# Shared expert: finished sums copied to their own buffer and turned a unit later in another bank

## The edit

The two sums of a group are copied into a buffer of their own (the place of the narrow attention's weights) instead of the silu buffers. ScalarE makes the copies after the silu of the unit at hand and ahead of the high part of its split. TensorE no longer turns the sums right behind the sixth down product: one sum is turned in each of the next two units, between the unit's up and down matmuls, into bank 7 (banks 6 and 7 for the last group). The next group's first down product waits for the copies instead of the adds. VectorE's adds move likewise to the next two units. The expert tiles wait for the last adds at their first down product instead of at their start. The load of the narrow attention's weights moves from the start of the stage into the tiles.

```diff
@@ -331,7 +331,9 @@
         scope.close()
 
 
-        raw4 = columns(kept, "narrow_attention_weights", KT * 3 * D).take(KT * 3 * D).rearrange("p (k c) -> p k c", k=KT)
+        raw4_all = columns(kept, "narrow_attention_weights", KT * 3 * D).take(KT * 3 * D)
+        raw4 = raw4_all.rearrange("p (k c) -> p k c", k=KT)
+        e_sum = [raw4_all[:, d * GT:(d + 1) * GT] for d in range(KT)]
         scope, scope_far = ExitStack(), ExitStack()
         wr = columns(scope, "experts_split", 2 * NSH * (UW + DW) + 4 * GT, F32R)
         FREED = 3 * 2 * THIRD - KT * 3 * D
@@ -595,6 +597,10 @@
                         at += n
             return out
 
+        def sum_bank(sums, d):
+
+            return bank[6 + d if sums == NG - 1 else 7]
+
         def offset(reg, last):
             return bass.RuntimeValue.of_register_unchecked(reg, min_val=0, max_val=last)
 
@@ -860,16 +866,21 @@
                 pe.wait_ge(e_h_lo, n + 1)
                 for d in range(KT):
                     if first:
-                        pe.wait_ge(e_added, KT * (sums - 1) + d + 1)
+                        pe.wait_ge(e_copied, KT * (sums - 1) + d + 1)
                     m = matmul3(bank[d][:, :], hi[:, d * P:(d + 1) * P], lo[:, d * P:(d + 1) * P], h_hi, h_lo, first, last)
                 m.then_inc(e_down, 1)
-                if last:
-                    for d in range(KT):
-                        pe.wait_ge(e_copied, KT * sums + d + 1)
-                        for b in range(GB):
-                            m = T.transpose(bank[d][:, b * P:(b + 1) * P], e_gate[d][:, b * P:(b + 1) * P], ident[:, :])
-                        m.then_inc(e_turned, 1)
-
+
+            def turn_sum(sums, d):
+                pe.wait_ge(e_copied, KT * sums + d + 1)
+                pe.wait_ge(a_added, NSTEP)
+                pe.wait_ge(e_added, KT * sums)
+                if sums < NG - 1:
+                    pe.wait_ge(e_added, KT * sums + d)
+                for b in range(GB):
+                    m = T.transpose(sum_bank(sums, d)[:, b * P:(b + 1) * P], e_sum[d][:, b * P:(b + 1) * P], ident[:, :])
+                m.then_inc(e_turned, 1)
+
+            unturned = []
             side.finish()
             side.add(last_group())
             pe.wait_ge(v_out, NSTEP)
@@ -878,10 +889,16 @@
                 if i < NUNIT:
                     up(i)
                 side.step()
+                if unturned:
+                    turn_sum(*unturned.pop(0))
                 if i >= LAG:
                     down(i - LAG)
+                    if UNITS[i - LAG][3]:
+                        unturned += [((i - LAG) // NSH, d) for d in range(KT)]
                 side.step()
             side.finish()
+            for sums, d in unturned:
+                turn_sum(sums, d)
 
 
 
@@ -918,6 +935,7 @@
                 at = offset(places[2 * n + 1], (E - 1) * 2 * D)
                 pe.wait_ge(t_hTs, n + 1)
                 pe.wait_ge(t_outs, n - 1)
+                pe.wait_ge(e_added, KT * NG)
                 pe.wait_ge(got_down, 16 * len(down_pieces()))
                 for i in range(2):
                     m = T.matmul(bank[6 + n % 2][:, 0:D], t_hT[n % 2][0:HALF, i, :],
@@ -925,7 +943,6 @@
                 m.then_inc(t_down.sem, 1)
 
             pe.wait_ge(tables_set, 1)
-            pe.wait_ge(e_added, KT * NG)
             for s in range(NTILE + 3):
                 if s % 2 == 0 and s < NTILE:
                     fetch_places(s // 2)
@@ -1747,17 +1764,18 @@
                 dve.wait_ge(e_h_lo, n - 1)
                 V.tensor_tensor(e_hid[u], e_gate[u], bank[4 + 2 * u][:, :], ALU.mult).then_inc(e_gated, 1)
 
-            def finish(n):
-                g, sums = UNITS[n][0], n // NSH
-                for d in range(KT):
-                    dve.wait_ge(e_turned, KT * sums + d + 1)
-                    settle_x(g)
-                    for b in range(GB):
-                        xs = X[:, g * GB + b, d * P:(d + 1) * P]
-                        m = V.scalar_tensor_tensor(out=xs, in0=bank[d][:, b * P:(b + 1) * P], scalar=shared_gate[:, g * GB + b:g * GB + b + 1],
-                                                   in1=xs, op0=ALU.mult, op1=ALU.add)
-                    m.then_inc(e_added, 1)
-                    settled[g] = (e_added, KT * sums + d + 1)
+            def add_sum(sums, d):
+                g, to = SHARED[sums], sum_bank(sums, d)
+                dve.wait_ge(e_turned, KT * sums + d + 1)
+                settle_x(g)
+                for b in range(GB):
+                    xs = X[:, g * GB + b, d * P:(d + 1) * P]
+                    m = V.scalar_tensor_tensor(out=xs, in0=to[:, b * P:(b + 1) * P], scalar=shared_gate[:, g * GB + b:g * GB + b + 1],
+                                               in1=xs, op0=ALU.mult, op1=ALU.add)
+                m.then_inc(e_added, 1)
+                settled[g] = (e_added, KT * sums + d + 1)
+
+            unadded = []
 
             def combine_pick(bb, k):
                 g, c = bb // GB, bb * TOPK + k
@@ -1779,10 +1797,14 @@
                     if i >= DVE_UNIT:
                         split_hidden(i)
                 side.step()
+                if unadded:
+                    add_sum(*unadded.pop(0))
                 if i >= LAG and UNITS[i - LAG][3]:
-                    finish(i - LAG)
+                    unadded += [((i - LAG) // NSH, d) for d in range(KT)]
                 side.step()
             side.finish()
+            for sums, d in unadded:
+                add_sum(sums, d)
 
 
             def tile_channels(n):
@@ -2430,45 +2452,46 @@
                 side.step()
 
 
-            gate_busy = [(a_scores, NSTEP)] * 2
-
-            def up(n):
+            def gate(n):
                 u = n % 2
                 act.wait_ge(e_up, 2 * n + 1)
-                act.wait_ge(*gate_busy[u])
+                act.wait_ge(a_scores, NSTEP)
+                act.wait_ge(e_gated, n - 1)
                 S.activation(e_gate[u], bank[2 + u][:, :], ACT.Silu).then_inc(e_silu, 1)
-                gate_busy[u] = (e_gated, n + 1)
+
+            def split_hidden(n):
+                u = n % 2
                 act.wait_ge(e_gated, n + 1)
                 act.wait_ge(e_down, n - 1)
                 act.wait_ge(a_output, NSTEP)
                 S.copy(e_split[u][0], e_hid[u]).then_inc(e_h_hi, 1)
 
-            def finish(n):
-                sums = n // NSH
+            def copy_sums(sums):
+                act.wait_ge(fill_done, 12 * NHG * NG)
                 for d in range(KT):
-                    act.wait_ge(e_down, n + 1)
-                    act.wait_ge(*gate_busy[d])
-                    S.copy(e_gate[d], bank[d][:, :]).then_inc(e_copied, 1)
-                    gate_busy[d] = (e_turned, KT * sums + d + 1)
+                    act.wait_ge(e_down, NSH * (sums + 1))
+                    act.wait_ge(e_turned, KT * (sums - 1) + d + 1)
+                    S.copy(e_sum[d], bank[d][:, :]).then_inc(e_copied, 1)
 
             side.finish()
             side.add(last_group())
             for i in range(NUNIT + LAG):
                 if i < NUNIT:
-                    up(i)
+                    gate(i)
+                if i >= LAG and UNITS[i - LAG][3]:
+                    copy_sums((i - LAG) // NSH)
+                if i < NUNIT:
+                    split_hidden(i)
                 if i in (1, 2):
                     split_weights(i + 3)
-                side.step()
-                if i >= LAG and UNITS[i - LAG][3]:
-                    finish(i - LAG)
-                side.step()
+                side.step(2)
             side.finish()
 
 
             def tile_gate(n):
                 act.wait_ge(t_up, n + 1)
                 act.wait_ge(t_gated, n - 1)
-                act.wait_ge(e_turned, KT * NG)
+                act.wait_ge(e_gated, NUNIT)
                 S.activation(t_gate[n % 2], bank[2 + n % 2][:, 0:EI], ACT.Silu).then_inc(t_silu.sem, 1)
 
             def tile_out(n):
@@ -3054,7 +3077,6 @@
                     sp.wait_ge(a_scores, GB * (NHG * NG - 1))
                 else:
                     sp.wait_ge(fill_done, 12 * NHG * NG)
-                    D_(raw4, io["wqkv1"]).then_inc(got_w4, 16)
                     fetch_value(6)
                     fetch_value(7)
                     sp.wait_ge(a_added, NSTEP)
@@ -3099,6 +3121,7 @@
                     k, half = divmod(n - 4, 2)
                     D_(c_raw[:, k, half * 512:(half + 1) * 512], io["wkvx"][:, k, half * 512:(half + 1) * 512]).then_inc(got_wkvx, 16)
                 if n == 8:
+                    D_(raw4, io["wqkv1"]).then_inc(got_w4, 16)
                     D_(c_bias, io["bkvx"][0:512].partition_broadcast(P)).then_inc(got_bkvx, 16)
                     D_(v_bias, io["bkvx"][512:].rearrange("(h d) -> d h", d=DH), allow_slow_non_contiguous=True).then_inc(got_bkvx, 16)
                 if n in CONTEXT_LOAD:
```

## The program it belongs to

```python
g = jnp.einsum('nh,ehi->eni', h, w_gate)          # 16 routed experts, 4 picked for each token
u = jnp.einsum('nh,ehi->eni', h, w_up)
y = jnp.einsum('eni,eih->enh', jax.nn.silu(g) * u, w_down)
routed = jnp.einsum('enh,ne->nh', y, comb)
shared = jax.nn.silu(h @ sh_gate) * (h @ sh_up) @ sh_down   # hidden width 704
sg = jax.nn.sigmoid(h @ sh_gate_w)
return (routed + sg * shared).reshape(orig)
```

## Baseline

| what | value |
| --- | --- |
| median of 3 runs | 1784.8 us (1784.56 to 1786.25) |
| the profiled execution: its time, its span | 1775.09 us, 1773.3 us |
| mean granted TensorE clock, share of the full one | 0.957 |
| TensorE matmul, weight load | 1588.2 us (90%), 1281.9 us (72%) |
| VectorE, ScalarE, GpSimd | 1116.2 us (63%), 946.6 us (53%), 554.5 us (31%) |
| shared expert's copies, transposes and adds | from 665.5 to 766.5 us of the span |

### Its profile

One profiled execution on the slowest core, in us unless ns is written; L12 is line 12 of the kernel. 1 busy time (PEld: TensorE's weight loads), 2 busy tenths in 40 slices (PEclk: granted clock), 3 DMA queues, 4 the chain that ended last, 5 costly groups with the idle time before them and its releaser, 6 DMA issues.

```text
span 1773.3 us, 26005 instructions
## 1 busy us (share of the span) xinstructions
PE 1588.2 (90%) x8599; PEld 1281.9 (72%) x8599; DVE 1116.2 (63%) x2497; ACT 946.6 (53%) x2996; POOL 554.5 (31%) x466
## 2 busy tenths in 40 slices
PE   6999999989998768899999769999979999999766
PEld 5888878877877556667777647777758888888534
DVE  3543675677477675454444465655467888877878
ACT  4666655556655643223323435676835565566556
POOL 2233332563254362311001554556131132211000
PEclk9999999999999988999999968989989999999988
DMA  7143234433444062133433411100031111000001
GB/s 268 31 165 127 95 121 140 153 125 105 151 156 151 30 166 66 60 103 124 129 106 115 145 46 31 43 4 25 1 140 30 33 42 34 12 1 1 1 1 48
DMA packets 85241, 147.33 MB, mean 83 GB/s; under 512 B 9700, under 2 KB 45172, under 8 KB 85108
## 3 DMA queue, kind: packets, MB, share of 16 engines
q1 hardware_dynamic: 78964, 128.89, 22.3%
q0 software_dynamic: 6144, 16.79, 3.0%
HBM read 86.65 MB, written 58.98 MB: 82 GB/s over the span
## 4 chain that ended last, share of the span: by engine, by line
PE 46%; DVE 9%; issue 3%; ACT 3%; POOL 2%; another core or an unknown queue 1%; DMA 0%; DVEq 0%; POOLq 0%; ACTq 0%
PE bank L1144 5%; PE bank L906 5%; PE bank L611 4%; PE bank L613 4%; PE bank L612 4%; PE bank L923 4%; PE bank L1135 3%; PE bank L1118 3%; PE bank L1023 2%; PE bank L1005 2%; PE bank L1107 1%; PE bank L1126 1%; PE bank L1012 1%; PE bank L897 1%; PE bank L914 1%
## 5 line engine op out<-in xcount | busy, mean ns | idle before, releaser
L2632 ACT ACTIVATE cross_attention_heads<-cross_attention_heads,small 128x128 f32<-128x128 f32 x256 | 99.6, 390 | 117.2 <-DVE small L2042 117.2
L806 PE MATMUL bank<-self_attention 128*128 128x256 f32 x512 | 125.6, 389 | 22.3 <-ACT self_attention L2376 18.9
L1144 PE MATMUL bank<-cross_attention,cross_attention_heads 128*128 128x256 f32 x512 | 122.1, 381 | 12.7 <-DVE residual L2056 8.2
L2737 POOL CAST qkv_weights_split<-self_attention 128x1024 fp32r<-128x1024 f32 x45 | 50.4, 1119 | 252.6 <-DMA self_attention<-in_wqkv 206.5
L806 PEld LDWEIGHTS bank<-self_attention 128*128 128x128 f32 x512 | 97.7, 194 | 41.2 <-issue 21.7
L2360 ACT ACTIVATE self_attention<-self_attention,small 128x128 f32<-128x128 f32 x256 | 100.2, 394 | 47.0 <-DVE small L1687 45.6
L611 PE MATMUL bank<-x_channel_major,qkv_weights_split 128*128 128x512 f32 x256 | 117.8, 460 | 6.5 <-DVE qkv_weights_split L1720 2.9
L2545 ACT ACTIVATE narrow_late<-bank,small 128x128 f32<-128x128 f32 x256 | 91.2, 376 | 51.4 <-DVE small L1913 50.9
L1144 PEld LDWEIGHTS bank<-cross_attention,cross_attention_heads 128*128 128x128 f32 x512 | 96.1, 190 | 31.2 <-DVE residual L2056 15.1
L2739 POOL TENSOR_TENSOR qkv_weights_split<-self_attention,qkv_weights_split 128x1024 fp32r<-128x1024 f32 x45 | 110.6, 2458 | 3.7
L906 PE MATMUL bank<-experts,tiles 128*128 x316 | 107.6, 463 | 0.2 <-DVE tiles L1792 0.2
(11 more groups left out here) (406 smaller groups left out, 4626.9 us busy)
## 6 DMA issues: line engine op xcount, KB each, us to landing
picked_inputs<-self_attention SPq DMA_DIRECT2D x64, 512.0 KB, 6.5
self_attention<-in_wqkv SPq DMA_DIRECT2D x48, 512.0 KB, 6.0
experts_far<-picked_inputs SPq DMA_DIRECT2D x79, 128.0 KB, 2.1
picked_outputs<-tiles SPq DMA_DIRECT2D x79, 128.0 KB, 1.7
self_attention<-in_wo SPq DMA_DIRECT2D x16, 512.0 KB
experts<-in_moe SPq DMA_DIRECT2D x4, 1408.0 KB
context_values<-context_out SPq DMA_DIRECT2D x16, 256.0 KB
cross_attention<-context_values SPq DMA_DIRECT2D x4, 1024.0 KB, 9.0
```

Of the source, the lines that this page charges most:

```text
L806: m = T.matmul(bank[7][:, 0:D], ZT_a[n % 2][:, h, :], wo_a[p % 2][:, h, :], start=h == 0, stop=h == HG - 1)
L1144: m = T.matmul(bank[7][:, 0:D], ZT_x[n % 2][:, h, :], x_wo[hg % 2][:, h, :], start=h == 0, stop=h == HG - 1)
L2632: m = S.activation(P_x[u][:, h, :], P_x[u][:, h, :], ACT.Exp, bias=negmax_x[u][:, h:h + 1], accum_out=sums_x[u][:, h:h + 1])
```

## On the chip

Run time stayed within half a per cent, down by 0.37%.

The changed kernel takes 1778.77 us in the median of 22 runs (1773.64 to 1787.35), the kernel before 1786.66 us in 22 runs (1779.33 to 1791.78) beside it. The ratio is 0.9963, with a 95% interval of 0.9951 to 0.9975: about 6.6 us faster, and between 4.5 and 8.8 us.

The account below looks back on a forecast made before the run. The prediction took TensorE to be limited by turns by its own matmuls and by chains through other engines. Gains of 1, 4, 4 and 1 us at the four group ends sum to 10: 1775 us, 8 in 10 between 1769 and 1782.5.

Parts of the forecast that it names:

- no work goes away: Whole stage: eight transposes, two copies and eight adds for each group remain; only TensorE's stops at group ends can be filled.
- First end: End of the first group: VectorE, with its 5.11 us scan, is the limit and its chain stays as long; 1 us gained.
- Second end: End of the second group: TensorE goes on at once, 2.9 us, plus some 1 us from multiply chain and clock; 4 us.
- Third end: End of the third group: ScalarE's 6.57 us stand stays, but an up and a down unit fit into it; 4 us.
- Last end: Ahead of the expert tiles: half of the 2.6 us wait for VectorE's last sums goes; 1 us.
- The moved load of the narrow attention's weights: In the expert tiles: the load moved there could hold up tile loads by 1 or 2 us.
- The strongest way to the other side: Third end's stall stays, TensorE meets its next dependency behind each end, tiles delayed; 1786 us; within 0.2% given 0.12.

## Review

### Why the forecast held, and which of its steps missed

The main cause of the gain is that TensorE stops for less at the group ends, where the two sums of a group's six units are finished: the turns of the sums (the transposes) stand a unit later in its queue, and the next unit's matmuls run where it stood. Its waits for ScalarE's copies of the sums fell from 20.0 to 7.5 us. Shown by halves, over the stage (from the silu of unit 7, the last one ahead of the first copies, to the first up matmul of the expert tiles): with the later turns but ScalarE's copies back behind the split, the kernel was 0.9954 of the old time (0.9924 to 0.9985), and the stage 5.76 us shorter, as with the whole change; with the copies sooner but the turns, adds and waits in their old order it was 0.9992 (0.9956 to 1.0028), the stage 1.27 us shorter. The two intervals overlap, so it is the stage that parts the halves. At the second end alone they are not parted: there the later turns gave 2.56 us and the sooner copies 2.47, and both together 1.67. The whole change measured 0.9963, about 6.6 us; 5.76 us of that stand in the stage itself.

The forecast was 1775 us, 10 us under the old time; the time was 1778.77 us, some 6.6 us under it by the ratio, in the direction named. The steps, one by one:

- That no work goes away and that TensorE's stops are what is to be had: right.
- First end, 1 us forecast because VectorE's chain, with a 5.11 us scan, is the limit: missed, and in its sign. It cost 0.57 us. That VectorE is the limit there was right, that its chain stays as long was not: for the recurrent mix it ends 14.58 us behind the silu of unit 7 instead of 16.70, since the adds of the finished sums now stand behind it, but TensorE only reaches its next wait sooner and stands 6.20 us. What the forecast left out is the clock. Before, TensorE was busy nearly up to that point, waited 1.58 us for this chain, and its matmuls went at a granted clock of 1.00; now it comes out of a 6.20 us wait at 0.50, 1.2 GHz, four transposes take 1.11 us instead of 0.66 and the six down matmuls start 0.43 us apart instead of 0.23. With the four moved transposes in front of them, that costs more than the 2.12 us that the chain came sooner. With that wait filled by 24 discarded matmuls the clock stayed at 1.00, the next silus came 1.61 us sooner, and this end gave 1.07 us, about what was forecast. The Trainium skill, TensorE: Matmul & The Clock Gate, in the part on HAM oscillation, has the same pattern: matmul groups that each follow a long wait start at the lower clock every time. The trace agrees, at 0.50 behind 6.20 us and, with the wait filled, 1.00 behind 1.53 us.
- Second end, 4 us forecast, 2.9 of it because TensorE goes on at once: the stop went, the size was not right. It gave 1.67 us. TensorE's 2.90 us stop went, but it then met its next dependency and waited 2.2 us for VectorE's routing chain. That chain starts from a softmax on ScalarE, which the change put behind the copies: it starts 1.50 us later behind the silu of unit 7, and only 0.57 of that come from the first end. With the copies at their old place this end gave 2.56 us.
- Third end, 4 us forecast for an up unit (12 matmuls) and a down unit (6) run while ScalarE stands on a releaser that the profile can't name: it gave 3.08 us. The up unit fitted; the down unit did not, as the turn ahead of it waits for copies which ScalarE, standing, had not made: TensorE still stood 3.34 us. The stand is tied to the last group's indirect stores. With these stores left out it is gone, and there the change gives 1.51 us; about half of the gain at this end is work fitted into the stand.
- Last end, 1 us forecast as half of the tiles' 2.6 us wait for VectorE's last adds: it gave 1.58 us. The tiles' first wait is now 1.8 us; what gave the rest no run parts.
- The moved load of the narrow attention's weights, 1 or 2 us of harm forecast as possible: none was seen. From the first to the last up matmul of the tiles it is 194.10 us both in the kernel before and in the one that has the moved load with the old order of turns (194.80 us with the whole change, 193.0 us with the wait at the first end filled).

So the sum was 5.76 us and not 10, and 1.57 us of the shortfall are the first end, 2.33 the second, 0.92 the third, against 0.58 more at the last.

The strongest way to the other side, that TensorE only meets its next dependency, was what happened at the first end, and in part at the second (a wait of 2.2 us in place of 2.90) and the third (3.34 in place of 6.72).

### What to carry to other kernels

Before an engine is let past a wait, look up what it meets next and who makes that: where another engine is the limit, the wait only changes its line, and where TensorE then waits longer in one piece, what follows can run at half the clock (here 0.50 behind 6.20 us). A stop is worth no more than the work that can run in it without what the stop holds up: here an up unit fitted and a down unit did not. Moving a copy ahead of other work on its engine also moves that work back; here it shifted gain from two group ends to a third and added nothing.

### What was not expected of the hardware

While the last group's 16 indirect stores, which GpSimd issues, were under way, ScalarE and VectorE stood on a releaser that the profile can't name: ScalarE 6.57 and VectorE 3.71 us in the kernel before, VectorE 6.46 and ScalarE 3.97 and 3.05 us in the changed one. VectorE in the timeline before:

```profile
735.10 0.69 DVE L1748 TENSOR_TENSOR experts<-experts,bank 128x512 f32<-128x512 f32 x1 [3.71 <-remote]
```

These are whole idle times. Of VectorE's 6.46 us, 3.04 lie behind the end of the silu that it multiplies (734.89), and of ScalarE's 6.57 us, 3.54 behind the end of VectorE's multiply (735.79); that much the engines' inputs don't explain. In the changed kernel both go on at 737.94 and 737.93 us, 2.4 us after the end of GpSimd's last issue (735.50) and beside the first tile loads, which the program lets go when these stores have landed:

```profile
737.79 30.22 SPq L3104 DMA_DIRECT2D experts_far<-picked_inputs  x8
```

Without the stores no such stand was left in either kernel. By which way these stores hold two other engines, no run here shows; that stays open.
